# Attention: first scores and first product of the next pair moved ahead of the turned maxima and their reading, and the projection behind the turned maxima

**Profile.** How to read it: one execution, slowest core, us unless ns; L and a number is a source line. 1 busy time by engine, 2 the same in 40 slices (tenths; PEclk the granted TensorE clock), 3 DMA queues, 4 the chain that set the end, 5 groups by cost and what they waited for, 6 DMA issues and landing times. The chain is left out here.

```text
span 2122.5 us, 31433 instructions
## 1 busy us (share of the span) xinstructions
PE 1432.5 (67%) x9624; PEld 1081.2 (51%) x9624; DVE 1356.9 (64%) x2766; ACT 1032.5 (49%) x2581; POOL 705.6 (33%) x709
## 2 busy tenths in 40 slices
PE   2199637933994023933688888888888888874590
PEld 2099613433993023923355555555555555544590
DVE  3855357557553256523488888888888888864641
ACT  2266425341662051613366666666666666643360
POOL 0088376002874702541022222222222222220425
PEclk9599858975997555965699999999999999995795
DMA  5022411010221110312000000000000000001122
GB/s 187 1 68 73 136 44 30 1 45 20 70 73 46 53 31 23 75 45 61 0 1 1 1 1 1 1 1 1 1 1 1 1 1 1 1 1 40 46 56 79
DMA packets 72493, 70.04 MB, mean 33 GB/s; under 512 B 12385, under 2 KB 63601, under 8 KB 72081
## 3 DMA queue, kind: packets, MB, share of 16 engines
q1 hardware_dynamic: 58736, 31.35, 5.2%
q0 software_dynamic: 13312, 27.29, 5.1%
q10 hardware_dynamic: 288, 9.47, 1.1%
HBM read 42.90 MB, written 25.17 MB: 32 GB/s over the span
## 5 line engine op out<-in xcount | busy, mean ns | idle before, releaser
L618 POOL DMA_INDIRECT m_xg<-xn_rows,m_row_of x224 | 257.7, 1150 | 252.1 <-POOLq L179 107.8
L661 ACT ACTIVATE m_hid<-m_h_ps,m_wb 128x128 f32<-128x128 f32 x896 | 255.7, 369 | 134.3 <-PE m_h_ps L687 133.5
L635 DVE COPY m_wb<-l_experts 128x1156 f32 x224 | 186.7, 834 | 169.5 <-DVE m_ys L647 151.6
L1483 ACT ACTIVATE pa_a<-pa_a 128x1024 f32<-128x1024 f32 (+1 forms) x192 | 168.6, 909 | 212.3 <-DVE pa_a L1388 212.3
L687 PE MATMUL m_h_ps<-m_xg_t,m_wb 128*128 128x128 f32 x1792 | 243.6, 280 | 0.5
L695 PE MATMUL m_y_ps<-m_wb,m_hid 128*128 128x128 f32 x1792 | 238.1, 276 | 1.4 <-ACT m_hid L661 1.4
L1462 POOL TENSOR_TENSOR pa_y_rstd<-pa_sq_sum,pa_head_eps 128x8 f32<-128x8 f32 x64 | 13.5, 211 | 664.6 <-DVE pa_sq_sum L1428 664.6
L687 PEld LDWEIGHTS m_h_ps<-m_xg_t,m_wb 128*128 128x128 f32 x1792 | 224.2, 197 | 1.9 <-issue 1.9
L695 PEld LDWEIGHTS m_y_ps<-m_wb,m_hid 128*128 128x128 f32 x1792 | 219.3, 193 | 2.1 <-ACT m_hid L661 2.1
L1605 PE MATMUL pa_s_ps<-pa_q_t,pa_k_t 64*128 64x512 f32 (+3 forms) x1024 | 191.4, 470 | 23.2 <-DVE pa_top_row L1408 21.9
L1388 DVE SCALAR_TENSOR_TENSOR pa_a<-pa_s_ps,pa_decay 128x1024 f32<-128x1024 f32 (+1 forms) x192 | 193.7, 1036 | 8.2 <-PE pa_s_ps L1605 8.2
(11 more groups left out here) (248 smaller groups left out, 2880.9 us busy)
## 6 DMA issues: line engine op xcount, KB each, us to landing
y_slots<-m_ys SPq DMA_DIRECT2D x224, 64.0 KB, 1.5
l_experts<-in_l_experts_dram ACTq DMA_DIRECT2D x2, 4624.0 KB, 14.7
xn_rows<-m_xn SPq DMA_DIRECT2D x32, 256.0 KB, 2.3
m_xg<-xn_rows,m_row_of POOLq DMA_INDIRECT x224, 3.0
m_yl<-y_slots,m_slot_of POOLq DMA_INDIRECT x128, 2.5
out_dram<-stream SPq DMA_DIRECT2D x1, 2048.0 KB, 8.7
mb_yl<-y_slots,m_slot_of POOLq DMA_INDIRECT x64, 2.5
pa_w_group<-in_w_group_dram SPq DMA_DIRECT2D x1, 768.0 KB, 5.8
```

Source lines behind the costliest of these rows:

```text
L618: pool.indirect_dma_start(xg[j % R][:, :], None, net.xn_rows, bass.IndirectOffsetOnAxis(ap=row_of[:, j:j + 1], axis=0)).then_inc(gathered[ ...
L635: c["w_ready"].by(dve.tensor_copy(wb[j % W_RING][:, :], flat(experts.weights[:, bass.ds(e, 1), :])))
L661: last = act.activation(hid[j % 2][:, k, :], h_ps[j % 2][:, k, :], ACT.Gelu, bias=wb[j % W_RING][:, B1_AT + k:B1_AT + k + 1])
L1483: c[f"squared_{part}"].by(act.activation(cols, cols, ACT.Square))
```

**Timings so far.**

| | before |
|---|---|
| time, median of 3 runs | 2123.14 us (2122.81 to 2125.15) |
| profiled execution | 2124.23 us, span 2122.5 us |
| attention's pairs | from 1059.7 us to 1899.1 us (first and last reading of the maxima) |
| 1600 to 1700 us: busy | PE 86.78, DVE 85.65, ACT 65.44, POOL 24.44 us; granted clock 1.00 |
| idle of DVE before L1408, until the turned maxima of L1629 | 78.5 us over 64 |
| first scores, x (L1605, four matmuls) | 1.13 us |
| scores y and z (L1605, twelve matmuls) | 1.83 us |
| projection (L1563, eight matmuls) | 1.99 us |
| product x (L1388) | 1.21 us |
| reading of the maxima (L1408) | 1.22 us |
| output group (L1653, sixteen matmuls) | 2.02 us |

**Task.**

```python
q = _rope(q); k = _rope(k)
s = jnp.einsum('bthd,bshd->bhts', q, k) * scale
logits = 2 * jnp.log(jnp.abs(s) + 1e-30) + log_G[:, :, :, None] - log_G[:, :, None, :]
logits = jnp.where(mask, logits, -jnp.inf)
m = jax.lax.stop_gradient(jnp.max(logits, axis=-1, keepdims=True))
a = jnp.exp(logits - m)
num = jnp.einsum('bhts,bshd->bthd', a, v)
den = jnp.sum(a, axis=-1).transpose(0, 2, 1)
y = num / (den[..., None] + 1e-06)
mu = jnp.mean(y, axis=-1, keepdims=True)
var = jnp.mean((y - mu) ** 2, axis=-1, keepdims=True)
y = (y - mu) / jnp.sqrt(var + 1e-09) * ln_w
return y.reshape(B, T, hq * d) @ w_proj
```

**Patch.** On TensorE the projection of the next pair moves from behind the z scores to ahead of the y scores, right behind the turned maxima of the pair before. The turning of the maxima is split: block 0, which needs no maximum taken, is turned ahead of `turn_o`, and the rest behind the x scores of the next pair. On VectorE `weigh(h + 1, "x")` stands ahead of `read_top(h)`, and `sum_squares(h - 1)` ahead of `add_group`. The x product now waits for `first_turned` instead of `top_turned`, since it overwrites block 0.

```diff
@@ VectorE
                     if part == "x":
                         c["decay_ready"].wait(dve, h + 1)
                         c["valued"].wait(dve, h)
-                        c["top_turned"].wait(dve, h)
+                        c["first_turned"].wait(dve, h)
...
                     weigh(h, "y")
                     weigh(h, "z")
+                    if h >= 1:
+                        sum_squares(h - 1)
                     if group_at(h) is not None:
                         add_group(group_at(h))
-                    if h >= 1:
-                        sum_squares(h - 1)
                     if h + 1 < heads:
                         rope(h + 1)
                     largest(h)
-                    read_top(h)
                     if h + 1 < heads:
                         weigh(h + 1, "x")
+                    read_top(h)
                     divide(h)
@@ TensorE
+                def turn_first(h):
+
+                    c["squared_x"].wait(pe, h + 1)
+                    c["weighed_y"].wait(pe, h + 1)
+                    for u in range(RATIO):
+                        last = pe.transpose(top_ps[:, u, 0:P], a[:, u, 0:P], net.ident[:, :])
+                    c["first_turned"].by(last)
+
                 def turn_top(h):
                     c["topped"].wait(pe, h + 1)
-                    c["weighed_y"].wait(pe, h + 1)
                     for u in range(RATIO):
-                        for t in range(TB):
-                            src = a if t == 0 else top
-                            last = pe.transpose(top_ps[:, u, t * P:(t + 1) * P], src[:, u, t * P:(t + 1) * P], net.ident[:, :])
+                        for t in range(1, TB):
+                            last = pe.transpose(top_ps[:, u, t * P:(t + 1) * P], top[:, u, t * P:(t + 1) * P], net.ident[:, :])
                     c["top_turned"].by(last)
...
                 for h in range(heads):
+                    if h + 1 < heads:
+                        project(h + 1)
                     score(h, "y")
                     score(h, "z")
                     if group_at(h) is not None:
                         output_group(group_at(h), h)
                     if h + 1 < heads:
-                        project(h + 1)
                         spread(h + 1)
                     value(h)
                     if h + 1 < heads:
                         mask(h + 1)
+                    turn_first(h)
                     turn_o(h)
                     if h + 1 < heads:
                         turn_qk(h + 1)
                     if h >= 1:
                         turn_y(h - 1)
-                    turn_top(h)
                     if h + 1 < heads:
                         score(h + 1, "x")
+                    turn_top(h)
```

More of the change, by code:

```diff
@@ L1361, in attend @@
                  "scored_x scored_y scored_z weighed_x weighed_y weighed_z squared_x squared_y squared_z "
-                 "topped_step topped top_turned top_read valued o_copied o_turned den_step den_ready y_raw y_squared sq_summed "
+                 "topped_step topped first_turned top_turned top_read valued o_copied o_turned den_step den_ready y_raw y_squared sq_summed "
                  "eps_added rstd_ready y_ready y_turned y_copied group_ready added")
```

**Effect.** The kernel now needs 0.62% more time.

| | before | after |
|---|---|---|
| time, median | 2123.23 us (2122.81 to 2125.15, 4 runs) | 2137.24 us (2135.51 to 2138.98, 4 runs) |
| ratio | | 1.0062, 95% interval 1.005 to 1.0075 |
| profiled execution | 2124.23 us, span 2122.5 | 2138.98 us, span 2137.3 |

The change makes the kernel 14.0 us slower, 0.62%. The profiled executions differ by 14.8 us of span.

A forecast was written before the change was run, and what follows sets the result against it. VectorE, 85 to 86% busy, was taken to bound the stage. Pairs grow 0.5 us without an output group and 0.35 with one: 0.85 per two pairs, times 31.5, is 27 us; slightly reduced, 2147 us, range 2130 to 2161.

The forecast's parts named there:

- The first scores cannot start earlier, since the keys end when the maxima end: TensorE: first scores need the keys, copied by 1510.95, last maximum 1511.10; VectorE idles almost as long, ahead of the first product.
- The y scores are short of cover behind the later reading: Second scores wait for the maxima's reading, covered only by the division; second product at 3.95 us, before 3.31.
- the forecast of 0.85 for two pairs: Attention pairs: 0.5 us more without an output group (13.1), 0.35 more with one (about 14.45); times 31.5 is 27 us.
- The projection in front of the y scores ends last: TensorE, from the end of the first scores: reading to 2.48 us, projection 0.8 to 2.75, then second scores to 3.9.
- Pairs with a group: 0.93 us of waits removed, and given back: Wait of 0.45 us ahead of rotation goes, some of 0.48 ahead of addition remains; scores 0.65 later; sum about 14.45.
- The other side, about 2108 us: Whole kernel faster if keys are ready 0.5 us earlier and removed waits of 0.93 come back whole; faster had chance 0.09.

**Why the prediction was right, and where a term was off.**

The kernel went from 2123.2 to 2137.2 us, ratio 1.0062 (1.005 to 1.0075). The forecast was slower, 2147 us, between 2130 and 2161. The main cause, as forecast: the change did not remove VectorE's wait, it moved it. The wait of 1.19 us for the turned maxima was replaced by one of 1.08 us (pairs without an output group) or 2.05 us (pairs with one) for the first scores, which wait for the keys. Behind the reordered work, the second product (of the y scores) became late by 0.24 us. Together that is 0.27 us in a pair without a group and 0.08 in one with, 10.8 us over the steady pairs; the rest of the 14 arises before and in the first pair.

- **The first scores cannot start earlier, since the keys end when the maxima end.** Right in the pairs without a group, where the keys end at 1521.20 us and the last maximum at 1521.35; in the pairs with one the keys ended 0.45 us behind the maxima even before the change (1525.65 against 1525.20), and end 0.83 behind them after it. That the keys now set the pair is shown by runs. One more copy of 0.58 us ahead of the keys costs the changed kernel 32 us and the kernel before nothing (ratio 1.0005, 0.9995 to 1.0014). Turning the keys ahead of the result gives the changed kernel 19 us (2118.11 us) and the kernel before nothing (1.0006, 0.9996 to 1.0015).
- **The y scores are short of cover behind the later reading.** Right in kind, too large in size, and this is the term that was off. I put the second product at 3.95 us behind the end of the first scores; it stood at 3.72 (1509.52 to 1513.24). The projection started 0.64 us behind that end and not 0.8, because the six turnings begin before the scores have ended, and took 1.89 us: the y scores started at 2.55 instead of 2.75. Everything behind it was forecast well: 4.14 to the end of the rotation (4.12), 3.82 to the keys (3.82), 1.22 to the next x product (1.2). The pair so took 12.85 us instead of my 13.1, and 14.19 instead of 14.45. (The sum also began at the end of the scores, while the pair is counted from the product, which starts 0.05 later.) With 0.23 taken off every pair, the forecast of 0.85 for two pairs becomes 0.39, and 27 us become 12; the steady pairs measured 10.8. That the whole came out at 14 and so nearer to the forecast of 24 is luck: it includes 4 us outside the steady pairs that the forecast did not have.
- **The projection in front of the y scores ends last, 0.27 us behind the reading (2.75 against 2.48).** It ended 0.12 behind it (1512.05 against 1511.93) and cost the y scores nothing in the steady pairs: with the projection alone put back behind the z scores, in the kernel after, the second product stood at the same 3.67 us behind the first, and the kernel took 2201.95 us. Without the early projection the reordered kernel thus loses 65 us more; the early projection alone, in the kernel before, is a loss of 42 us (2166.89 us).
- **Pairs with a group: 0.93 us of waits removed, and given back.** Right. I expected some of the 0.48 us ahead of the addition to stay; none did. But the wait ahead of the next first product grew from 1.19 to 2.05 us, 0.86 more, because the value products stand behind the addition (TensorE waits 0.77 us for it) and their copy and turning stand ahead of the keys. The other losses are those of a pair without a group, 0.35 us, and 0.16 came back, as the addition of the rotated parts (L1378) took 1.46 us instead of 1.62; that makes 0.12, and 0.08 was measured.
- **The other side, about 2108 us, if the keys came 0.5 us earlier and the removed waits came back whole.** Neither happened in the kernel as changed. That the keys were the right condition is seen when queries and keys are turned ahead of the result: the first product waited about 0.3 us less, and the kernel took 2118.11 us, less than the kernel before.
- **Not in the forecast:** 1.7 us in the first pair, where no reading holds the y scores and the early projection does delay them (y product 3.98 us behind the x product instead of 1.71). Further 1.8 us at the start of the attention, where the first projection ran at a granted clock of 0.50, the level of 1.2 GHz (3.75 us), and before the change at 1.00 (1.97 us). Whether the change causes this is open.

In small pieces the 0.27 us by which a pair without a group grew are these: the wait ahead of the x product is 0.11 less than the one ahead of the reading was, but the y product lost 0.24 (a new wait of 0.16, and the 0.08 by which it used to overlap the instruction before it), and the division lost 0.11, since it now directly follows the reading that it needs (it started 0.08 before the end of the x product, and now 0.03 behind the end of the reading). That leaves 0.03 unaccounted for.

**What to carry to other kernels.**

A wait in a tuned loop is often the meeting of two chains that end together. Moving the waiter behind other work changes only which chain it waits for, unless that work's own input is earlier: read when it is ready before you put it first. A cheap way to see which chain ends last is to lengthen one by a copy of known size, or to exchange two items on it, in both orders; here the same exchange was worth nothing before the change and 19 us behind it. And an instruction moved ahead of a reduction also leaves the place where it hid the next producer: count what cover remains there.

**What the runs showed of the hardware.**

The clock of TensorE depends on the order. With the projection alone put back behind the z scores in the changed kernel, TensorE was busy 643 us of the 800 from 1100 to 1900 us, against 678 in the changed kernel, and the mean granted clock was 0.97 and not 1.00. The trace shows where, in a row of the timeline and in windows of 4 us of that kernel:

```profile
1790.40 2.77 PE L1605 MATMUL pa_s_ps<-pa_q_t,pa_k_t 64*128 64x384 f32 x12 [1.74 <-DVE pa_top_row L1408]
...
1784.00:1788.00 4.00, 3.05 (x22) 2.06 (x22) 2.37 (x4) 3.04 (x8) 0.34 (x1) 1.00 0.00 0
1788.00:1792.00 4.00, 2.26 (x14) 1.58 (x14) 3.31 (x5) 1.61 (x2) 0.00 (x0) 0.83 0.00 0
1792.00:1796.00 4.00, 4.00 (x27) 3.30 (x25) 2.79 (x4) 1.65 (x3) 1.09 (x2) 0.75 0.02 4
1796.00:1800.00 4.00, 4.00 (x26) 2.06 (x25) 2.92 (x4) 1.72 (x5) 1.79 (x2) 1.00 0.00 0
```

The clock fell behind a pause of 1.74 us, in which TensorE waited for the reading, and was back in a window behind one in which it had worked all the time. The twelve matmuls of the y and z scores took 2.77 us here and 1.57 at full clock (1516.32). The pause alone does not decide it: every pair of this kernel has it, and only 13 of 62 are slow. They are 21.5 us longer in sum than their like at 1.00, which is the 22 us by which the pairs at full clock fall short of the measured time.

The clock at the start of the attention differs too. All five profiled kernels with the early projection or the early first scores ran the attention's first projection slowly (3.75 us), and all three with the old order of both ran it fast (1.96 or 1.97 us), though the same instructions stand ahead of it. These are eight executions, and why is open.

VectorE and GpSimd slow each other. In the kernel after, the addition of the rotated parts (L1378) takes 0.96 us in the pair without a group; in the pair with one, where GpSimd normalises (L1469) from 1503.53, it takes 1.46. In the kernel before it was 1.62 there, beside a normalisation that starts at 1521.22:

```profile
1521.46 1.62 DVE L1378 TENSOR_TENSOR pa_qk<-pa_rope_a,pa_rope_b 128x768 f32<-128x768 f32 x1
```

Of the maxima's first step (L1398), which takes 0.95 us alone and 1.80 beside the normalisation, the timeline of the kernel after shows both:

```profile
1503.53 1.04 POOL L1469 TENSOR_TENSOR pa_y<-pa_y,pa_y_rstd 128x512 f32<-128x512 f32 x1
...
1503.93 1.46 DVE L1378 TENSOR_TENSOR pa_qk<-pa_rope_a,pa_rope_b 128x768 f32<-128x768 f32 x1
...
1505.31 0.95 DVE L1398 TENSOR_TENSOR pa_top<-pa_a 128x768 f32<-128x768 f32 x1
...
1517.41 0.96 DVE L1378 TENSOR_TENSOR pa_qk<-pa_rope_a,pa_rope_b 128x768 f32<-128x768 f32 x1
...
1517.72 1.55 POOL L1469 TENSOR_TENSOR pa_y<-pa_y,pa_y_rstd 128x512 f32<-128x512 f32 x1
...
1518.29 1.80 DVE L1398 TENSOR_TENSOR pa_top<-pa_a 128x768 f32<-128x768 f32 x1
```

The Trainium skill, page "SBUF — State Buffer", section "SBUF: two separate sides", says that the two share a port pair as an exclusive lock, which a VectorE instruction with two SBUF inputs also takes against a GpSimd one that reads SBUF. This trace agrees: the L1398 that starts at 1518.29 ends at 1520.09, which is 0.82 us behind the end of the normalisation (1519.27), about its whole length alone. The L1378 that starts at 1503.93 likewise ends 0.82 us behind the normalisation beside it (1504.57). The other way round, the normalisation that starts while L1378 runs takes 1.55 us instead of 1.04.
